# Row scales read from PSUM, an earlier first tile, later first sums, and an interleaved last pair in a graph layer

### Which function is being tuned?

```python
h = relu((x - mean(x)) / sqrt(var(x) + 1e-5))      # x: 8192 x 256 fp32, by row
a = adj.astype(float32)                            # adj: 8192 x 8192 int32, zeros and ones
x1 = a @ h / sum(a, axis=1, keepdims=True)
out = x + concatenate([x1, h], axis=1) @ weight + bias     # weight: 512 x 256
```

### What does the change do?

Four things. (1) `norm_scale` keeps the first estimate r0 of each row's scale, and minus mean times r0, in a part of the PSUM bank acc_c that is not used until later; every operation of the chain then has one operand in PSUM, and the last two no longer wait for each other. It has one operation more. (2) The first tile's row scale follows its own statistics directly; the second tile's statistics come after the weight's maximum; ScalarE's order is changed to match. (3) The first chunk's two transposes come at steps 26 and 28 (before: 26 and 27), and its three sums together at the end of step 31 (before: one each at steps 28, 29 and 30). (4) In the last pair chunks 2 and 3 are multiplied product by product, with M7 last instead of M3, and the combination works with M3 early and adds M7 straight from PSUM into the one output half that needs it; each output half is stored by one DMA (before: four).

```diff
--- before.py
+++ after.py
@@ -42,7 +42,7 @@
     NORM_AT = {j0 - 3: g for g, (j0, j1) in enumerate(GROUPS) if j0 >= 4}
     STATS_AT = {0: (4, 5, 6, 7), 1: (8,), 2: (9,), 3: (10,), 4: (11,), **{j - STATS: (j,) for j in range(12, NQ)}}
     LOAD_AT = 26
-    FILL_AT = 26
+    FILL_AT = (26, 28)
 
     assert Q == 4 and F == 256 and FO == 256 and F * SCALE ** 2 < 65504 ** 2 and NB == 16 and NP == 32
 
@@ -115,6 +115,7 @@
         p_t = [ps(f"p_t{i}", [P, 2, FC, P], fp32) for i in range(2)]
         p_max = ps("p_max", [P, 512], fp32)
         p_gz = [acc_a, acc_b]
+        r0, mr0 = [acc_c[:, 2 * NQ * n:2 * NQ * (n + 1)].rearrange("p (j u) -> p j u", j=NQ) for n in range(2)]
         acc = {M1: acc_a[:, 0, 0:256], M2: acc_a[:, 0, 256:512], M6: acc_a[:, 1, 0:256], M4: acc_a[:, 1, 256:512],
                M7: acc_b[:, 0, 0:256], M5: acc_b[:, 1, 0:257], M3: acc_c[:, 0:257]}
 
@@ -242,13 +243,10 @@
             with sp.Fori(1, NP) as p:
                 send(p - 1)
                 load_z(p)
-            sp.wait_ge(fin_done, 2 * NP - 1)
-            for g in range(Q):
-                sp.dma_start(row_v[NP - 1, g, :, FO:2 * FO], res[K * g:K * g + K, 1]).then_inc(sent, 16)
-            sp.wait_ge(fin_done, 2 * NP)
-            for g in (0, 1):
-                sp.dma_start(row_v[NP - 1, g, :, 0:FO], res[K * g:K * g + K, 0]).then_inc(sent, 16)
-            sp.wait_ge(sent, 16 * Q * (NP + 1))
+            for m in range(2):
+                sp.wait_ge(fin_done, 2 * NP - 1 + m)
+                sp.dma_start(row_v[NP - 1].rearrange("g k (m f) -> g k m f", m=2)[:, :, m], res[:, m]).then_inc(sent, 16)
+            sp.wait_ge(sent, 16 * Q * (NP - 1) + 32)
 
         @block.gpsimd
         def _(pool):
@@ -383,8 +381,8 @@
                 act.dma_start(xb[0][K * g:K * g + K, :, 0], tiles_of(x, 0, g)[:, :, 0:F]).then_inc(x_first, 16)
             act.dma_start(wsb[:, :, 1, :], weight.rearrange("(s c p) f -> s p c f", s=2, p=P)[1]).then_inc(w_in, 16)
             sqrt_var(0)
+            relu(0)
             sqrt_var(1)
-            relu(0)
             high_hT(0)
             relu(1)
             high_weight()
@@ -414,17 +412,14 @@
                 take(used_a, p * CHUNKS + CHUNKS, pc[:, M1:M2 + 1, 0:256], acc_a[:, 0].rearrange("p (s f) -> p s f", s=2))
                 take(acc_done, p * 3 + 1, pc[:, M5], acc[M5])
                 take(acc_done, p * 3 + 2, pc[:, M6:M4 + 1:M4 - M6, 0:256], acc_a[:, 1].rearrange("p (s f) -> p s f", s=2))
-                take(acc_done, p * 3 + 3, pc[:, M7, 0:256], acc[M7])
                 if not isinstance(p, int) or p < NP - 1:
-                    take(used_b, p * CHUNKS + CHUNKS, pc[:, M3], acc[M3])
+                    take(acc_done, p * 3 + 3, pc[:, M7, 0:256], acc[M7])
+                take(used_b, p * CHUNKS + CHUNKS, pc[:, M3], acc[M3])
 
             pair(0)
             with act.Fori(1, NP - 1) as p:
                 pair(p)
             pair(NP - 1)
-            act.wait_ge(fin_done, 2 * NP)
-            for g in (2, 3):
-                act.dma_start(row_v[NP - 1, g, :, 0:FO], res[K * g:K * g + K, 0]).then_inc(sent, 16)
 
         @block.vector
         def _(dve):
@@ -453,15 +448,17 @@
                 j = slice(*GROUPS[g])
                 mean, var = mv[:, j, :, 0], mv[:, j, :, 1]
                 dve.wait_ge(std_ready, g + 1)
-                step(nc.vector.reciprocal(rs[:, j], std[:, j]))
-                step(nc.vector.scalar_tensor_tensor(out=r1[:, j], in0=var, scalar=EPS, in1=rs[:, j],
+                step(nc.vector.reciprocal(r0[:, j], std[:, j]))
+                step(nc.vector.scalar_tensor_tensor(out=r1[:, j], in0=var, scalar=EPS, in1=r0[:, j],
                                                     op0=ALU.add, op1=ALU.mult))
-                step(nc.vector.scalar_tensor_tensor(out=r1[:, j], in0=r1[:, j], scalar=-0.5 * SCALE, in1=rs[:, j],
+                nc.vector.scalar_tensor_tensor(out=mr0[:, j], in0=mean, scalar=-1.0, in1=r0[:, j],
+                                               op0=ALU.mult, op1=ALU.mult)
+                step(nc.vector.scalar_tensor_tensor(out=r1[:, j], in0=r1[:, j], scalar=-0.5 * SCALE, in1=r0[:, j],
                                                     op0=ALU.mult, op1=ALU.mult))
-                step(nc.vector.scalar_tensor_tensor(out=rs[:, j], in0=r1[:, j], scalar=1.5 * SCALE, in1=rs[:, j],
-                                                    op0=ALU.add, op1=ALU.mult))
-                nc.vector.scalar_tensor_tensor(out=nb[:, j], in0=mean, scalar=-1.0, in1=rs[:, j],
-                                               op0=ALU.mult, op1=ALU.mult).then_inc(norm_ready, 1)
+                nc.vector.scalar_tensor_tensor(out=rs[:, j], in0=r1[:, j], scalar=1.5 * SCALE, in1=r0[:, j],
+                                               op0=ALU.add, op1=ALU.mult)
+                nc.vector.scalar_tensor_tensor(out=nb[:, j], in0=r1[:, j], scalar=1.5 * SCALE, in1=mr0[:, j],
+                                               op0=ALU.add, op1=ALU.mult).then_inc(norm_ready, 1)
 
             def low_hT(j):
                 dve.wait_ge(hT_high, j + 1)
@@ -568,9 +565,9 @@
 
             dve.wait_ge(consts, 1)
             norm_stats(0)
-            norm_stats(1)
             norm_scale(0)
             largest_weight()
+            norm_stats(1)
             norm_scale(1)
             scale_factors()
             low_hT(0)
@@ -588,10 +585,8 @@
                     low_hT(s + TRANS)
                 for j in STATS_AT.get(s, ()):
                     norm_stats(j)
-                if FILL_AT <= s < FILL_AT + 2:
-                    blocks(0, 0, 0, s - FILL_AT)
-                if FILL_AT + 2 <= s < FILL_AT + 5:
-                    left_sum(0, 0, s - FILL_AT - 2)
+                if s in FILL_AT:
+                    blocks(0, 0, 0, FILL_AT.index(s))
                 if s == NQ:
                     blocks(0, 1, 0, 0)
                     blocks(0, 1, 0, 1)
@@ -599,6 +594,9 @@
                     left_sum(0, 1, s - NQ - 1)
                 if 0 <= s + REST < NQ:
                     low_forms(s + REST)
+                if s == NQ - 1:
+                    for i in range(3):
+                        left_sum(0, 0, i)
             left_sum(0, 1, 2)
 
             def finish_last():
@@ -613,37 +611,40 @@
                     dve.wait_ge(evac, p * 5 + i)
                     return nc.vector.tensor_tensor(pc[:, parts, 0:H], pc[:, parts, 0:H], pc[:, parts, H:2 * H], ALU.add)
 
-                def scale_row(m):
-                    nc.vector.reciprocal(rdeg[:, m:m + 1], deg[:, m:m + 1]).then_inc(rdeg_ready, 1)
-                    dve.wait_ge(rdeg_ready, p + 1 + (1 - m))
-
                 def last_row(m):
-                    nc.vector.scalar_tensor_tensor(out=res[:, m], in0=cb[:, 2 * m:2 * m + 2].rearrange("p s f -> p (s f)"),
+                    return nc.vector.scalar_tensor_tensor(out=res[:, m], in0=cb[:, 2 * m:2 * m + 2].rearrange("p s f -> p (s f)"),
                                                    scalar=rdeg[:, m:m + 1], in1=zt[:, m],
-                                                   op0=ALU.mult, op1=ALU.add).then_inc(fin_done, 1)
-
-                joined(1, slice(M1, M2 + 1))
-                step(1, joined(2, slice(M5, M5 + 1)))
-                nc.vector.tensor_scalar(deg[:, 1:2], pc[:, M5, 256:257], dscale[:, 0:1], None, ALU.mult)
-                step(2, joined(3, slice(M6, M4 + 1, M4 - M6)))
-                scale_row(1)
-                step(3, nc.vector.tensor_tensor(cb[:, 0:5:4], pc[:, M1:M1 + 1, 0:H].broadcast_to([P, 2, H]),
-                                                pc[:, M2:M6 + 1, 0:H], ALU.add))
-                step(4, joined(4, slice(M7, M7 + 1)))
-                step(5, nc.vector.tensor_tensor(cb[:, 5], cb[:, 4], pc[:, M7, 0:H], ALU.add))
-                nc.vector.tensor_tensor(cb[:, 1:4:2], cb[:, 4:6], pc[:, M5:M5 + 1, 0:H].broadcast_to([P, 2, H]),
-                                        ALU.subtract)
-                step(6, nc.vector.tensor_tensor(cb[:, 2], cb[:, 5], pc[:, M4, 0:H], ALU.add))
+                                                   op0=ALU.mult, op1=ALU.add)
+
+                def add_last(part):
+                    return nc.vector.scalar_tensor_tensor(
+                        out=res[:, 1].rearrange("p (s f) -> p s f", s=2), in0=acc_b[:, 0:1, part * H:part * H + H].broadcast_to([P, 2, H]),
+                        scalar=rdeg[:, 1:2], in1=res[:, 1].rearrange("p (s f) -> p s f", s=2), op0=ALU.mult, op1=ALU.add)
+
+                step(1, joined(1, slice(M1, M2 + 1)))
+                nc.vector.tensor_tensor(cb[:, 0], pc[:, M1, 0:H], pc[:, M2, 0:H], ALU.add)
+                step(2, joined(2, slice(M5, M5 + 1)))
+                step(3, nc.vector.tensor_scalar(deg[:, 1:2], pc[:, M5, 256:257], dscale[:, 0:1], None, ALU.mult))
+                nc.vector.reciprocal(rdeg[:, 1:2], deg[:, 1:2]).then_inc(rdeg_ready, 1)
+                step(4, joined(3, slice(M6, M4 + 1, M4 - M6)))
```

(50 more changed lines are left out.)

### What does the profiler show before the change?

One profiled execution on the slowest core, in us unless ns is written; L12 is line 12 of the kernel. 1 busy time (PEld: TensorE's weight loads), 2 busy tenths in 40 slices (PEclk: granted clock), 3 DMA queues, 4 the chain that ended last, 5 costly groups with the idle time before them and its releaser, 6 DMA issues.

```text
span 917.9 us, 20996 instructions
## 1 busy us (share of the span) xinstructions
PE 888.5 (97%) x8066; PEld 788.4 (86%) x8066; DVE 824.3 (90%) x1063; ACT 172.1 (19%) x331; POOL 483.2 (53%) x613
## 2 busy tenths in 40 slices
PE   4999989999999999999999999999999999999997
PEld 3888878888888888888888888888888888888886
DVE  6999999988888888998898889889988888889995
ACT  4988831111110000111111111111000011111110
POOL 1889894345555555545555444455545545554430
PEclk9999999999999999999999999999999999999999
DMA  8755469999999999999999999999999999999931
GB/s 227 198 155 140 96 145 215 220 221 214 204 190 187 199 188 200 202 198 201 184 199 192 191 191 192 192 183 199 193 192 190 191 196 197 198 190 195 187 66 34
DMA packets 93654, 168.75 MB, mean 184 GB/s; under 512 B 10432, under 2 KB 12096, under 8 KB 93632
## 3 DMA queue, kind: packets, MB, share of 16 engines
q0 software_dynamic: 69632, 134.23, 80.5%
q1 hardware_dynamic: 23472, 33.78, 12.7%
q10 hardware_dynamic: 528, 0.46, 0.2%
HBM read 285.87 MB, written 16.78 MB: 330 GB/s over the span
## 4 chain that ended last, share of the span: by engine, by line
PE 82%; DVE 11%; POOL 3%; DMA 2%; issue 1%; ACT 0%; SPq 0%; POOLq 0%
PE acc_a L701 46%; PE acc_b L701 23%; PE acc_c L701 12%; DVE stats L446 2%; DVE ring L468 2%; DVE stage L475 2%; DVE forms L480 1%; DMA stage<-in_adj_dram 1%; POOL forms L273 1%; DVE mv L449 1%; POOL work L280 1%; DVE work L459 1%; POOL work L282 1%; DVE work L457 1%; POOL work L283 0%
## 5 line engine op out<-in xcount | busy, mean ns | idle before, releaser
L701 PE MATMUL acc_a<-forms,ring 128*128 128x256 f16 x4096 | 488.6, 272 | 1.1 <-ACT work L373 0.6
L701 PEld LDWEIGHTS acc_a<-forms,ring 128*128 128x128 f16 x4096 | 399.3, 98 | 50.3 <-DVE ring L518 1.0
L286 POOL DMA_DIRECT2D stage<-in_adj_dram x256 | 148.6, 583 | 252.0 <-DVE ring L522 217.7
L701 PE MATMUL acc_b<-forms,ring 128*128 128x257 f16 (+1 forms) x2048 | 266.5, 273 | 0.3 <-DVE ring L530 0.3
L701 PEld LDWEIGHTS acc_b<-forms,ring 128*128 128x128 f16 x2048 | 199.7, 98 | 25.3 <-DVE ring L530 1.0
L522 DVE STREAM_TRANSPOSE ring<-stage 128x1024 uint32<-128x1024 uint32 x128 | 155.3, 1213 | 27.6 <-PE acc_c L701 27.6
L534 DVE TENSOR_TENSOR ring<-ring 128x2048 f16<-128x2048 f16 x128 | 160.7, 1256 | 4.3
L410 ACT ACTIVATE work<-acc_a 128x512 f32<-128x512 f32 x64 | 38.3, 598 | 670.9 <-PE acc_a L701 670.9
L518 DVE STREAM_TRANSPOSE ring<-stage 128x1024 uint32<-128x1024 uint32 x128 | 158.4, 1237 | 1.9 <-DMA stage<-in_adj_dram 1.8
L701 PE MATMUL acc_c<-forms,ring 128*128 128x257 f16 x1024 | 133.8, 273 | 0.0
L538 DVE TENSOR_TENSOR ring<-ring 128x1024 f16<-128x1024 f16 x128 | 115.7, 904 | 4.3
(11 more groups left out here) (68 smaller groups left out, 535.5 us busy)
## 6 DMA issues: line engine op xcount, KB each, us to landing
stage<-in_adj_dram POOLq DMA_DIRECT2D x256, 512.0 KB, 9.0
out_dram<-stage SPq DMA_DIRECT2D x64, 128.0 KB, 2.2
work<-out_dram SPq DMA_DIRECT2D x128, 64.0 KB, 2.5
out_dram<-work SPq DMA_DIRECT2D x124, 64.0 KB, 1.7
stage<-in_x_dram SPq DMA_DIRECT2D x60, 128.0 KB, 2.8
stage<-in_x_dram SPq DMA_DIRECT2D x6, 64.0 KB, 2.8
ring<-in_L_gnn_weight_dram SPq DMA_DIRECT2D x2, 128.0 KB, 3.5
ring<-in_L_gnn_weight_dram ACTq DMA_DIRECT2D x1, 256.0 KB, 3.5
```

What stands on the lines that cost most here:

```text
L286: pool.dma_start(stage[K * q:K * q + K, slot], adj_v[p, y, q]).then_inc(staged[slot], 16)
L701: last = nc.tensor.matmul(acc[to], ring_e[:, b, left, w, :, e], forms[:, 2 * (8 * y + w0 + w) + e, right, 0:width], start=(fresh and c == ...
```

### How fast was the old version?

| what | value |
|---|---|
| median of three runs | 919.55 us (918.8 to 919.58) |
| the profiled execution's own time | 919.62 us |
| its span, first to last instruction | 917.9 us |
| TensorE busy, whole span | 888.5 us (97%) |
| VectorE busy, whole span | 824.3 us (90%) |
| GpSimd busy, whole span | 483.2 us (53%) |
| stretch 40 to 60 us: TensorE, VectorE, ScalarE, GpSimd busy | 19.20, 19.62, 18.10, 17.89 us of 20 |
| stretch 60 to 80 us: the same | 17.43, 19.55, 16.27, 16.79 us of 20 |
| stretch 150 to 700 us: TensorE busy | 549.29 us of 550 |
| VectorE L475 (reads PSUM and SBUF, 128x512), 32 times | 738 to 739 ns each |
| VectorE L534 of the first chunk | 2.60 us, starting at 117.12 us |
| same line, chunk 3 of the last pair | 1.23 us |
| first matmul of the second part | at 125.18 us |
| granted TensorE clock | 0.998 |

### Did it help?

New time over old: 0.9928, so faster.

The changed kernel takes 913.05 us, median of six runs (911.32 to 913.31), against 919.57 us for the kernel before in the same session (918.67 to 919.92): a ratio of 0.9928, 95% interval 0.9918 to 0.9938, so 6.5 us less. The profiled execution took 913.09 us, with a span of 911.4 us (before: 917.9).

A forecast was written before the change was run, and what follows sets the result against it. TensorE was taken to bound the adjacency part (busy 549.29 of 550 us), leaving gains before and behind it: 919.55 - 4.5 (row scales) - 0.8 (first tile) - 2.1 (end) = 912.2 us, range 909.5 to 915.5 us.

The forecast's parts named there:

- The row scales: Before the adjacency part: a PSUM operand avoids the wait for GpSimd, saving 7 us on VectorE, of which 4.5 us counted.
- The first tile: At the start: the first tile's scale moves about 1.0 us of work into VectorE's 2.38 us x wait; 0.8 us counted.
- The sums: First chunk's sums, ahead of the last z: same work before the same M5 wait, perhaps other collisions; counted as 0.
- the way to slower: PSUM operands fail, added operation costs, sums hold M5 5 us: about 922.5 us; slower by over 0.2% had chance 0.03.
- The end: Behind the last matmul: M7 last saves 1.7 us on VectorE, one store instead of two 0.4 us; 2.1 us together.

### Why was the prediction right, and where its terms were off?

The forecast was 912.2 us, between 909.5 and 915.5 us, with a chance of 0.92 for faster. Measured were 913.05 us (0.9928 of the kernel before, 0.9918 to 0.9938). The direction and the main mechanism were right; one term of the sum failed outright, and others were mis-sized, in part against each other.

**The row scales: right in mechanism, undersized.** The step said that an operand in PSUM spares VectorE the wait for GpSimd, saves 7 us on VectorE, and brings 4.5 us of it. This is the main cause of the measured gain. With the two operands (the first estimate of each row's scale, and its product with minus the mean) put back in SBUF, and nothing else changed, the kernel took 919.45 us, 1.0009 of the kernel before (0.9999 to 1.0018). In the profiles the last matmul came 5.75 us later than with PSUM, where 4.5 us had been counted. One group of scales cost VectorE 1.00 us instead of 2.07 us, 7.5 us over seven groups. TensorE's waits for VectorE in the first part were 8.6 us before, 6.4 us with the change but SBUF operands, and 1.6 us with the whole change: TensorE was less full than "busy 19.20 of 20 us" suggested, and took more of the gain than was allowed for. From 40 to 80 us it is now busy without a gap. The Trainium skill, "SBUF — State Buffer", section "Who interferes with whom", says that a VectorE instruction with two SBUF inputs contends with a GpSimd instruction that reads SBUF, and one with at most one SBUF input, outside the two-port modes, does not. The trace agrees: 155 to 170 ns on average with one input in PSUM, 372 to 772 ns with both in SBUF for the operations that follow a wait of their own; one of these ended together with GpSimd's 1.16 us operation, and in the one group of four tiles that ran while GpSimd was still idle each took 0.17 us.

**The first tile: right, undersized.** The step counted 0.8 us for making the first tile's row scale during VectorE's wait for the second tile. With the old order of the first two tiles the second part (the product with the adjacency) began at 116.03 us. It began at 114.81 us with the new order in an execution where x landed at nearly the same time (4.32 and 4.27 us), and at 114.36 us in one where x landed 0.4 us earlier. So the move is worth about 1.2 us. It does more than fill the 2.38 us wait for x: the weight's maximum and the scale factors start earlier too.

**The sums: counted as 0, in truth two effects.** The first chunk's three sums now stand directly ahead of the last tile's z, for which the chunk's product M5 waits, and M5 waited 3.42 us. With the sums put back to their old steps M5 started at 118.30 us and the last matmul ended at 902.88 us; with the wait, in an execution at full clock, M5 started at 119.68 us and the last matmul ended at 902.94 us. So the wait itself costs next to nothing in these profiles: without it TensorE waits in the second pair, partly for a transpose that itself had waited 1.63 us for adjacency data. The prediction named M5's wait as the way to slower and sized it at 5 us; it missed that nearly all of it is given back, and that it can cost by the clock. In the changed kernel's profile the granted clock stood at half for some 3 us behind the wait, and 1.67 us were lost there. The same wait, 3.41 us, was followed by the half clock, and the same loss, in the profile with SBUF operands, and by none in the two with eight stores and with the old first tiles.

**The end: the failed step.** It promised 1.7 us from VectorE and 0.4 us from "one store instead of two in a row", 2.1 us in all. The first half held: VectorE ended 1.51 us behind the last matmul instead of 3.33 us. The second was wrong in sign: from VectorE's end to the end of the span it was 4.83 us instead of 2.80 us, as the single stores of 128 rows kept only about a quarter of the DMA engines busy (share 0.23 to 0.27). That the few engines are the reason is read from this share and from the packets; a single store spread over more engines was not tried. The kernel before with the last pair's part alone (M7 last, the new combination, two single stores) took 919.44 us, 0.9999 of its time without (0.9990 to 1.0009). With the eight small stores back in the changed kernel that stretch was 3.34 us.

**The ledger.** By the profiles the last matmul came 6.71 us earlier than before, and behind it 0.21 us were lost: 6.5 us, as timed. Of the 6.71 us, 5.75 us went with the PSUM operands; the rest of the change, with the half clock's 1.67 us already paid, left 0.96 us. The predicted 5.3 us ahead of it was 1.4 us short, and the predicted 2.1 us behind it did not come. That the total came within 1 us is in part luck: the two errors partly cancelled. The parts do not add up exactly, as later waits absorb or return some of each.

### What carries over to other kernels?

When tiny VectorE operations take many times their shortest duration while GpSimd is busy, look at where their inputs lie: one input in a free corner of PSUM can be worth more than any reordering, and the chain then took the same time, to 7 ns an operation, in all seven groups of this kernel. Judge a removed TensorE wait by where the last matmul ends, not by the wait: the next limit may hand it back, and a wait that is free at full clock may cost when the clock falls behind it. At the end of a kernel count the engines that a store uses, by the DMA share, before merging small stores into one.

### What did the runs show of the hardware that was not expected?

- The two stores of 128 rows of 1 KB, each written as four groups of 32 rows, kept the DMA share at 0.23 to 0.27 for 3 us; stores of 32 rows reached 0.43 to 0.50.
- The same wait of TensorE, 3.41 to 3.42 us, was followed by the half clock in the profiles of the changed kernel and of its version with SBUF operands (from M5's start to M3's start 5.17 and 5.16 us, against 3.50 us at full clock: 1.67 and 1.66 us lost), and by none in those with eight stores and with the old first tiles. The kernels with this wait scattered by 2.0 to 4.0 us over their executions, those without it by 0.7 to 1.6 us. In the kernels with the wait the slower executions show the lower mean granted clock: with eight stores 909.34 and 909.58 us at 0.999, 911.23 us at 0.998, 912.35 us at 0.996; with the old first tiles 912.64 us at 0.998 and 915.52 us at 0.995. So the clock goes with this scatter; that it makes all of it is not shown.
- In the chain with SBUF inputs and the new order only the operations behind a semaphore wait were held up (372 to 772 ns); those issued right behind their predecessor took 154 and 155 ns, though both their inputs lay in SBUF too.
